# A graph-mixing layer with LayerNorm: all output pairs in one block, the last tiles on quarters in full fp32

## The chip, the cores and the metric

The kernel runs on 8 cores of one Trainium2 chip. Each core computes its own 16 of the 128 graphs and exchanges nothing with the others. The metric is the device time of the slowest core in microseconds. Cores 0 to 3 are on one die, 4 to 7 on the other. The engines are TensorE (PE), VectorE (DVE), ScalarE (ACT), GpSimd (POOL) and SyncE (SP), which issues most DMAs.

## The reference

`x` is 128 graphs of 64 nodes with 512 features, `adj` is one 64 x 64 mask for all of them, and there are four 512 x 512 weights.

```python
z_l, z_g, v = h @ W_lang.T, h @ W_grav.T, h @ W_V.T            # h = x
zn = z_l / max(norm(z_l), 1e-8)
A_l = max(zn @ zn.T, 0) * not_eye                               # per graph, 64 x 64
A_g = exp(-max(|z_g|^2 + |z_g|^2.T - 2 z_g @ z_g.T, 0) / (2 sigma^2)) * not_eye
K_l, K_g = row_stochastic(A_l * adj), row_stochastic(A_g * adj)
K = w_l * K_l + (1 - w_l) * K_g                                 # w_l = sigmoid(gate_logit)
out = (K @ v) @ W_O.T
result = layernorm(x + out)                                     # over 512 features, eps 1e-5
```

## The kernel before

A core's rows are two groups (g = 0, 1) of 512 rows, each of four tiles (t = 0 to 3) of 128 rows. A tile holds two graphs of 64 nodes. The weights of values and output are multiplied first (c = W_V.T W_O.T, in four parts), so that a tile's value is `v = h c`, one 128 x 512 product, and its output is `x + K v`.

Most products are made from operands split in two fp32r parts, a rounded one (`hi`) and its residual (`lo`), as three products: hi x hi, hi x lo, lo x hi. ScalarE writes `hi` when it evacuates a PSUM bank, DVE then writes `lo`. A value tile `("v", g, t)` takes 12 products of 512 columns (line 497); the last tile (1,3) is made in two halves of 256 columns, `("v", 1, 3, 0)` and `("v", 1, 3, 1)`.

The output bank is first *seeded* with the rows of `x` (ACT, `seed`, line 637); `K v` is then added by TensorE. There are three ways. `out_pair(g, t)` (line 525) takes tiles t and t + 1 at once in full fp32 on quarters (64 x 64) of the array; each graph is 64 rows of contraction and 64 rows of output. The host has exchanged the inner two of the four graphs in those pairs, so that row half 0 of the array holds the graphs of one output tile and row half 1 those of the other: the two row halves write two different banks. `out_job` (line 513) serves (1,2) and the first half of (1,3) with three full-array products of `kT_hi`, `kT_lo`, `v_hi` and `v_lo`, where `kT_hi` and `kT_lo` are block-diagonal and zero elsewhere. `last_out_job` (line 537) serves the second half of (1,3) in full fp32 on the whole array with `last_kT`, which GpSimd gathers (line 340), and `last_v`, which ScalarE evacuates in two pieces (line 614).

Behind each output tile comes LayerNorm: DVE takes statistics (line 879) and their aggregate (line 893), GpSimd makes the inverse root and the shift in batches (`scales`, lines 349 to 362), ScalarE normalises the tile (`normalise`, line 680) and SP stores it (line 288). The last tile has statistics per half (line 885); its first half is centred by DVE and scaled by ScalarE, its second normalised by DVE (line 919) and stored by SP (line 291). ScalarE adds LayerNorm's epsilon to the last tile through a term of its statistics (line 664).

The order is written out by hand for each engine, and every engine works strictly in its own order. A list `order` numbers the jobs, and semaphores count them: `ring_filled` (TensorE is done with a job), `hi_written` and `lo_written` (an evacuation), `seeded`, `out_ready`. Products that are not of a named bank go round four banks, ring0 to ring3. The two halves of `("v", 1, 3)` reuse the banks of `("v", 1, 1)` and `("v", 1, 2)`, so `take` makes TensorE wait for the evacuation of these first. The order of TensorE's last third is v(0,0) to v(0,3), v(1,0), the pairs (0,0) and (0,2), v(1,1), v(1,2), the pair (1,0), v(1,3,0), out(1,2), v(1,3,1), out(1,3,0), and the last half.

## Time and profile before

| | us |
|---|---|
| median of 3 runs (lowest, highest) | 103.64 (102.63, 104.26) |
| the profiled execution: its time | 103.03 |
| its span, first to last instruction of the slowest core (core 5) | 101.3 |
| spans of the 8 cores | 100.2 to 101.3 |
| PE busy, matmuls | 95.1 (94%) |
| DVE busy | 44.8 (44%) |
| ACT busy | 43.5 (43%) |
| POOL busy | 16.0 (16%) |
| mean granted TensorE clock, over the cores | 0.984 to 1.000 |

Time is the device's own figure for an execution; the span leaves out what lies around the first and the last instruction. Busy shares are means over the whole span. A matmul's duration in a row is longer than the distance to the next, since matmuls are pipelined: what a product costs TensorE is the distance between starts. In a row of the timeline, "x2" says how many records were merged, and what stands in brackets is the idle time just before and what ended it.

### The profile page before, as it was taken

The page shows a single profiled execution, that of the slowest core. Times are in us where ns is not written, and L with a number is a line of the kernel's source. Part 1 is how long each engine was busy: PE and PEld are TensorE (multiplying, and loading weights), DVE is VectorE, ACT ScalarE, POOL GpSimd, SP SyncE. Part 2 cuts the span into 40 slices and gives each one's busy share as a digit, 9 for nine tenths or more (in the row PEclk, how much of TensorE's full clock was granted, in tenths as well). Part 3 has the DMA queues.
Part 4 walks back from the last instruction along what each step waited for, and adds up shares of the span by engine and source line. Part 5 has one row for each costly group of instructions (what it writes and reads, how often), then busy time and mean ns, then how long its engine had stood idle before and what let it go on. Part 6 is the DMA issues. An engine that isn't in the chain of part 4 may idle for free.

```text
span 101.3 us, 2009 instructions; the slowest of 8 cores (100.2 to 101.3 us)
## 1 busy us (share of the span) xinstructions
PE 95.1 (94%) x660; PEld 78.2 (77%) x660; DVE 44.8 (44%) x100; ACT 43.5 (43%) x83; POOL 16.0 (16%) x54
## 2 busy tenths in 40 slices
PE   5999999999999999999999999999999999999900
PEld 5988888888888988888888898888888865858800
DVE  1072799045544880046100168223660067708860
ACT  2533244788766202245222430222742244777670
POOL 5000002000002028000000002800000013642830
PEclk9999999999999999999999999999999999999996
DMA  0898999999999000200030000020001200143164
GB/s 4 223 230 249 304 304 303 291 286 286 244 274 333 30 0 2 80 23 6 2 103 1 0 6 0 2 83 20 0 0 28 83 0 0 40 170 147 73 238 170
DMA packets 7930, 11.74 MB, mean 116 GB/s; under 512 B 1904, under 2 KB 2672, under 8 KB 7920
## 3 DMA queue, kind: packets, MB, share of 16 engines
q1 hardware_dynamic: 7488, 11.23, 37.2%
q10 hardware_dynamic: 432, 0.39, 1.3%
q8 instruction: 5, 0.08, 0.3%
q14 instruction: 5, 0.04, 0.1%
HBM read 9.50 MB, written 2.11 MB: 115 GB/s over the span
## 4 chain that ended last, share of the span: by engine, by line
PE 89%; DVE 2%; ACT 2%; issue 1%; POOL 1%; POOLq 1%; DVEq 0%; ACTq 0%
PE ring L415 22%; PE ring L497 19%; PE ring L398 11%; PE ring L434 9%; PE gram L549 8%; PE gram L415 5%; PE gram L409 4%; PE aux L415 3%; PE spare_bank L415 3%; PE ring L463 3%; PE gram L525 1%; PE gram L405 1%; PE aux L525 1%; ACT stage L680 1%; DVE stats L879 1%
## 5 line engine op out<-in xcount | busy, mean ns | idle before, releaser
L596 ACT ACTIVATE zT<-ring 128x512 f32<-128x512 f32 x12 | 7.2, 597 | 17.7 <-PE ring L415 16.0
L497 PE MATMUL ring<-w_hi,hT_hi 128*128 128x512 f32 (+1 forms) x36 | 13.4, 371 | 0.0
L497 PE MATMUL ring<-w_lo,hT_hi 128*128 128x512 f32 (+1 forms) x36 | 13.2, 365 | 0.0
L497 PE MATMUL ring<-w_hi,hT_lo 128*128 128x512 f32 (+1 forms) x36 | 13.1, 365 | 0.0
L780 DVE TENSOR_TENSOR w_lo<-stage,w_hi 128x512 fp32r<-128x512 f32 x16 | 10.5, 690 | 5.1 <-ACT w_hi L588 5.0
L415 PE MATMUL ring<-hT_hi,w_hi 128*128 128x512 f32 x32 | 12.6, 392 | 0.0
L415 PE MATMUL ring<-hT_hi,w_lo 128*128 128x512 f32 x32 | 12.5, 389 | 0.0
L415 PE MATMUL ring<-hT_lo,w_hi 128*128 128x512 f32 x32 | 12.5, 389 | 0.0
L776 DVE TENSOR_TENSOR w_lo<-ring,w_hi 128x512 fp32r<-128x512 f32 (+1 forms) x6 | 3.9, 648 | 17.4 <-ACT w_hi L596 17.4
L497 PEld LDWEIGHTS ring<-w_hi,hT_hi 128*128 128x128 f32 x36 | 6.8, 188 | 2.7 <-issue 1.6
L596 ACT ACTIVATE w_hi<-ring 128x512 fp32r<-128x512 f32 (+1 forms) x6 | 3.4, 563 | 12.1 <-PE ring L398 11.1
L588 ACT ACTIVATE w_hi<-stage 128x512 fp32r<-128x512 f32 x12 | 7.1, 625 | 3.2 <-DMA stage<-wT_grav 3.2
L549 PEld LDWEIGHTS gram<-zT 128*64 128x64 f32 x256 | 7.6, 138 | 0.7 <-issue 0.7
L549 PE MATMUL gram<-zT 128*64 128x64 f32 x256 | 7.9, 223 | 0.0
L497 PEld LDWEIGHTS ring<-w_hi,hT_lo 128*128 128x128 f32 x36 | 6.8, 188 | 1.1
L497 PEld LDWEIGHTS ring<-w_lo,hT_hi 128*128 128x128 f32 x36 | 6.8, 188 | 1.1
L787 DVE TENSOR_TENSOR hT_lo<-stage,hT_hi 128x512 fp32r<-128x512 f32 x8 | 5.3, 688 | 4.7 <-ACT hT_hi L592 4.7
L415 PEld LDWEIGHTS ring<-hT_hi,w_hi 128*128 128x128 f32 x32 | 6.0, 188 | 1.3
L415 PEld LDWEIGHTS ring<-hT_hi,w_lo 128*128 128x128 f32 x32 | 6.0, 188 | 1.3
L415 PEld LDWEIGHTS ring<-hT_lo,w_hi 128*128 128x128 f32 x32 | 6.0, 188 | 1.2
L596 ACT ACTIVATE stage<-ring 128x512 f32<-128x512 f32 x6 | 3.6, 592 | 6.5 <-PE ring L497 6.5
L398 PE MATMUL ring<-w_hi 128*128 128x512 f32 x16 | 6.3, 396 | 0.0
(151 smaller groups left out, 162.8 us busy)
## 6 DMA issues: line engine op xcount, KB each, us to landing
stage<-x SPq DMA_DIRECT2D x2, 1024.0 KB, 10.3
stage<-xT SPq DMA_DIRECT2D x7, 256.0 KB, 8.9
out<-stage SPq DMA_DIRECT2D x7, 256.0 KB, 2.0
stage<-wT_grav SPq DMA_DIRECT2D x4, 256.0 KB, 8.7
stage<-w_v SPq DMA_DIRECT2D x4, 256.0 KB, 5.7
stage<-wT_o SPq DMA_DIRECT2D x4, 256.0 KB, 8.0
stage<-wT_lang SPq DMA_DIRECT2D x3, 256.0 KB, 8.0
spread<-cols_dram SPq DMA_DIRECT2D x4, 128.0 KB, 2.8
```

Of the source, the lines that this page charges most:

```text
L398: last = pe.matmul(psum, a, b, start=(n == 1), stop=(n == 3 * len(pairs)))
L409: pe.matmul(gram_banks[0][:, 0:2 * P], rows_[:, 0:P], rows_, start=True, stop=True)
L415: last = pe.matmul(bank(("z", g, w, j)), a[w][:, c, j * P:(j + 1) * P], b[g][:, c, :], start=(c == 0 and n == 0), stop=(c == DC - 1 and n ...
L434: pe.matmul(bank(("z", g, w, j))[:, cols_], a[w][:, c, j * P:(j + 1) * P], b[g][:, c, cols_], start=start, stop=False, skip_group_check=j ...
L463: last = pe.matmul(bank(("z", g, w, j)), a[w][:, c, j * P:(j + 1) * P], b[g][:, c, :], start=False, stop=(n == 2), skip_group_check=j < DC ...
L497: last = pe.matmul(bank(name), a[g][:, c, tile], b[:, c, cols_], start=(c == 0 and n == 0), stop=(c == DC - 1 and n == 2))
L549: last = pe.matmul(gram[g][a * N:(a + 1) * N, t, w, :], zT[g][w][:, c, graph], zT[g][w][:, c, graph], start=(w == LANG and t == 0 and c == 0),
L588: act.activation(w_hi[w][:, c, :], stage[W_SLOT[w]][:, c, :], ACT.Copy).then_inc(w_hi_ready[w], 1)
L596: act.activation(dst, bank(name), ACT.Copy).then_inc(hi_written, 1)
L776: dve.tensor_tensor(dst, bank(name), hi_part.bitcast(F32), ALU.subtract).then_inc(lo_written, 1)
L780: dve.tensor_tensor(w_lo[w][:, c, :], stage[W_SLOT[w]][:, c, :], w_hi[w][:, c, :].bitcast(F32), ALU.subtract).then_inc(w_lo_ready[w], 1)
L787: dve.tensor_tensor(hT_lo[g][:, c, :], stage[XT_SLOT[g]][:, c, :], hT_hi[g][:, c, :].bitcast(F32), ALU.subtract).then_inc(h_lo_ready[g], 1)
```

## The change

All three pairs now stand in one block behind v(1,1). `out_job` no longer uses split parts: it takes, for each of the tile's two graphs, one full-fp32 product on a quarter of the array, with row half a of the contraction and row half a of the output, both in the tile's one bank. The same form serves the last half in its two pieces. out(1,2) moves behind both halves of v(1,3) and behind out(1,3,0). So the split parts of kT and of the last values go away, with the ScalarE and DVE instructions that wrote them, `last_kT` with GpSimd's gather, and three memsets at GpSimd's start. The normalise of (1,0) moves from ScalarE to DVE (`normalise_by_dve`), and SP waits for that one at its store; the epsilon of the last tile is added by DVE (`add_last_eps`); GpSimd takes tiles (1,0) and (1,1) as one batch of two; ScalarE's seeds of (1,2) and (1,3,0) change places.

```diff
-    BATCHES = ((0, 1), (1, 1), (2, 2), (4, 1), (5, 1))
+    BATCHES = ((0, 1), (1, 1), (2, 2), (4, 2))
...
-              ("out", 0, 0), ("out", 0, 1), ("out", 0, 2), ("out", 0, 3), ("v", 1, 1), ("v", 1, 2),
-              ("out", 1, 0), ("out", 1, 1), ("v", 1, 3, 0), ("out", 1, 2), ("v", 1, 3, 1), ("out", 1, 3, 0),
-              ("out", 1, 3, 1)]
+              ("v", 1, 1), ("out", 0, 0), ("out", 0, 1), ("out", 0, 2), ("out", 0, 3),
+              ("out", 1, 0), ("out", 1, 1), ("v", 1, 2), ("v", 1, 3, 0), ("v", 1, 3, 1), ("out", 1, 3, 0),
+              ("out", 1, 2), ("out", 1, 3, 1)]
...
-        last_kT = sb("last_kT", [P, P])
-        last_v = sb("last_v", [P, D // 2])
+        last_v = v_full[LAST[0]][:, LAST[1], HALVES[1]]
...
-                    sp.wait_ge(out_ready[g], t + 1)
+                    if (g, t) == (1, 0):
+                        sp.wait_ge(dve_out_ready, 1)
+                    else:
+                        sp.wait_ge(out_ready[g], t + 1 - g)
...
-            pool.memset(eps_mass[:, :], EPS_LN * D).then_inc(consts, 1)
             pool.memset(least_sum[:, :, :], EPS_DEG).then_inc(consts, 1)
-            pool.memset(kT_hi[:, :, :].bitcast(F32), 0.0).then_inc(consts, 1)
-            pool.memset(kT_lo[:, :, :].bitcast(F32), 0.0).then_inc(consts, 1)
-            pool.memset(last_kT[:, :], 0.0).then_inc(consts, 1)
-            pool.wait_ge(consts, 9)
+            pool.wait_ge(consts, 5)
...
-            gather_last_kT()
...
-                v_name = ("v",) + name[1:]
-                pe.wait_ge(kT_hi_ready, 2)
-                pe.wait_ge(kT_lo_ready, 2)
+                pe.wait_ge(kT_ready, g + 1)
                 pe.wait_ge(seeded, SEED_COUNT[name])
-                pe.wait_ge(hi_written, HI_COUNT[v_name])
-                for n, (a, b) in enumerate(((kT_hi, v_hi), (kT_lo, v_hi), (kT_hi, v_lo))):
-                    if n == 2:
-                        pe.wait_ge(lo_written, LO_COUNT[v_name])
-                    last = pe.matmul(bank(name), a[:, t - 2, :], b[:, t, cols_], start=False,
-                                     stop=(n == 2), skip_group_check=True)
+                pe.wait_ge(hi_written, HI_COUNT[("v",) + name[1:]])
+                for a in range(2):
+                    rows_a = slice(a * N, (a + 1) * N)
+                    last = pe.matmul(bank(name)[rows_a, :], kT_own[g][rows_a, t, :], v_full[g][rows_a, t, cols_],
+                                     start=False, stop=True, skip_group_check=True)
                 last.then_inc(ring_filled, 1)
...
-                pe.wait_ge(last_kT_ready, 2)
+                g, t = LAST
+                pe.wait_ge(kT_ready, g + 1)
                 pe.wait_ge(seeded, SEED_COUNT[name])
                 for i, piece in enumerate(LAST_PIECES):
                     pe.wait_ge(hi_written, HI_COUNT["v", *LAST, 1] + i)
-                    last = pe.matmul(bank(name)[:, piece], last_kT[:, :], last_v[:, piece], start=False, stop=True,
-                                     skip_group_check=True)
+                    for a in range(2):
+                        rows_a = slice(a * N, (a + 1) * N)
+                        last = pe.matmul(bank(name)[rows_a, piece], kT_own[g][rows_a, t, :], last_v[rows_a, piece],
+                                         start=False, stop=True, skip_group_check=True)
                 last.then_inc(ring_filled, 1)
...
             v_job(("v", 1, 0))
+            v_job(("v", 1, 1))
             out_pair(0, 0)
             out_pair(0, 2)
-            v_job(("v", 1, 1))
+            out_pair(1, 0)
             v_job(("v", 1, 2))
-            out_pair(1, 0)
             v_job(("v", 1, 3, 0))
-            out_job(("out", 1, 2))
             v_job(("v", 1, 3, 1))
             out_job(("out", 1, 3, 0))
+            out_job(("out", 1, 2))
             last_out_job()
...
-                if name[1:] in PAIRED:
-                    hi(name, v_full[name[1]][:, name[2], :])
-                else:
-                    hi(name, v_hi[:, name[2], columns_of(name)])
+                hi(name, v_full[name[1]][:, name[2], columns_of(name)])
...
             seed_behind_values(("out", 1, 1), ("v", 1, 0))
-            last_kT_part()
+            v_part(("v", 1, 1))
             normalise(0, 0)
-            seed_behind_output(("out", 1, 2), 0)
-            v_part(("v", 1, 1))
             normalise(0, 1)
             seed_behind_output(("out", 1, 3, 0), 1)
             v_part(("v", 1, 2))
+            seed_behind_output(("out", 1, 2), 0)
             normalise(0, 2)
+            v_part(("v", 1, 3, 0))
             normalise(0, 3)
             seed_behind_output(("out", 1, 3, 1), 2)
-            v_part(("v", 1, 3, 0))
-            normalise(1, 0)
             last_v_pieces()
             normalise(1, 1)
-            add_eps_to_last()
             normalise(1, 2)
             scale_first_half()
...
-                dve.wait_ge(stats_ready, i + halves)
-                if (g, t) == LAST:
-                    dve.wait_ge(eps_added, 1)
+                dve.wait_ge(stats_ready, i + 1 + (2 if i >= LATE else 0))
...
+            def add_last_eps():
+
+                i = GROUPS * TILES - 1
+                dve.wait_ge(stats_ready, i)
+                dve.tensor_scalar(stats[:, i, 0, 2:3], stats[:, i, 0, 2:3], EPS_LN * D, None,
+                                  ALU.add).then_inc(stats_ready, 1)
+
+            def normalise_by_dve():
+
+                dve.wait_ge(rstd_ready, TILES + 1)
+                dve.wait_ge(moments_ready, TILES + 1)
+                dve.tensor_scalar(rows[1][:, 0, :], bank(("out", 1, 0)), moments[:, TILES, 0:1], rstd[:, TILES:TILES + 1],
+                                  ALU.subtract, ALU.mult).then_inc(dve_out_ready, 1)
...
-                if t == 1:
-                    last_kT_part()
-            v_part(("v", 1, 2))
             statistics(1, 0)
             aggregate(1, 0)
             statistics(1, 1)
             aggregate(1, 1)
-            v_part(("v", 1, 3, 0))
+            normalise_by_dve()
+            half_statistics(0)
+            add_last_eps()
             statistics(1, 2)
             aggregate(1, 2)
-            add_late_eps()
-            half_statistics(0)
+            add_late_eps(LATE)
             half_statistics(1)
             aggregate(1, 3)
             centre_first_half()
```

How this moves the instructions is shown at three places. The first is TensorE's end, from behind v(1,0). L497 (now L479) are value products, of which the first of each job is shown, L525 (L504) pairs, L513 (L492) and L537 (L519) the other outputs. Before:

```order
L525 MATMUL gram<-stage,kT_own 64x512 [waits kT_ready,seeded,hi_written]
...
L525 MATMUL spare_bank<-stage,kT_own 64x512 x2
...
L497 MATMUL ring<-w_hi,hT_hi 128x512 [waits hi_written]
...
L525 MATMUL ring<-stage,kT_own 64x512 [waits kT_ready,seeded,hi_written]
...
L497 MATMUL ring<-w_hi,hT_hi 128x256 [waits hi_written]
...
L513 MATMUL gram<-w_hi,kT_hi 128x512 [waits kT_hi_ready,kT_lo_ready,seeded,hi_written]
L513 MATMUL gram<-w_hi,kT_lo 128x512
L513 MATMUL gram<-w_lo,kT_hi 128x512 [waits lo_written]
...
L513 MATMUL spare_bank<-w_hi,kT_hi 128x256 [waits kT_hi_ready,kT_lo_ready,seeded,hi_written]
L513 MATMUL spare_bank<-w_hi,kT_lo 128x256
L513 MATMUL spare_bank<-w_lo,kT_hi 128x256 [waits lo_written]
L537 MATMUL aux<-last_v,last_kT 128x128 [waits last_kT_ready,seeded,hi_written]
```

And now:

```order
L479 MATMUL ring<-w_hi,hT_hi 128x512 [waits hi_written]
...
L504 MATMUL gram<-stage,kT_own 64x512 [waits kT_ready,seeded,hi_written]
...
L504 MATMUL ring<-stage,kT_own 64x512 [waits kT_ready,seeded,hi_written]
...
L479 MATMUL ring<-w_hi,hT_hi 128x512 [waits hi_written]
...
L479 MATMUL ring<-w_hi,hT_hi 128x256 [waits hi_written]
...
L479 MATMUL ring<-w_hi,hT_hi 128x256 [waits hi_written]
...
L492 MATMUL spare_bank<-stage,kT_own 64x256 [waits kT_ready,seeded,hi_written]
L492 MATMUL spare_bank<-stage,kT_own 64x256
L492 MATMUL gram<-stage,kT_own 64x512 [waits kT_ready,seeded,hi_written]
L492 MATMUL gram<-stage,kT_own 64x512
L519 MATMUL aux<-stage,kT_own 64x128 [waits kT_ready,seeded,hi_written]
...
L519 MATMUL aux<-stage,kT_own 64x128 [waits hi_written]
```

The pair into ring stands directly behind the other two, and the product into gram for (1,2) is ahead of the very last ones, each output being two products of 64 rows.

The second place is ScalarE's order from the normalise of (0,0) on (L680, now L644, normalises; L596, now L578, evacuates; L637, now L609, seeds). Before:

```order
L680 ACTIVATE stage<-gram,shift,rstd 128x512 [waits shift_ready]
L637 ACTIVATE gram<-stage 128x512 [waits out_ready0,rows_loaded1]
L596 ACTIVATE stage<-ring 128x512 [waits ring_filled]
L680 ACTIVATE stage<-spare_bank,shift,rstd 128x512 [waits shift_ready]
L637 ACTIVATE spare_bank<-stage 128x256 [waits out_ready0,rows_loaded1]
L596 ACTIVATE w_hi<-ring 128x512 [waits ring_filled]
L680 ACTIVATE stage<-aux,shift,rstd 128x512 [waits shift_ready]
L680 ACTIVATE stage<-gram,shift,rstd 128x512 [waits shift_ready]
L637 ACTIVATE aux<-stage 128x256 [waits out_ready0,rows_loaded1]
L596 ACTIVATE w_hi<-ring 128x256 [waits ring_filled]
L680 ACTIVATE stage<-ring,shift,rstd 128x512 [waits shift_ready]
L614 ACTIVATE last_v<-ring 128x128 [waits ring_filled]
```

And now, from the evacuation of v(1,1):

```order
L578 ACTIVATE stage<-ring 128x512 [waits ring_filled]
L644 ACTIVATE stage<-gram,shift,rstd 128x512 [waits shift_ready]
L644 ACTIVATE stage<-spare_bank,shift,rstd 128x512 [waits shift_ready]
L609 ACTIVATE spare_bank<-stage 128x256 [waits out_ready0,rows_loaded1]
L578 ACTIVATE stage<-ring 128x512 [waits ring_filled]
L609 ACTIVATE gram<-stage 128x512 [waits out_ready0,rows_loaded1]
L644 ACTIVATE stage<-aux,shift,rstd 128x512 [waits shift_ready]
L578 ACTIVATE stage<-ring 128x256 [waits ring_filled]
L644 ACTIVATE stage<-gram,shift,rstd 128x512 [waits shift_ready]
L609 ACTIVATE aux<-stage 128x256 [waits out_ready0,rows_loaded1]
L593 ACTIVATE stage<-ring 128x128 [waits ring_filled]
L593 ACTIVATE stage<-ring 128x128
```

Before, v(1,1) is evacuated in the third row and v(1,2) in the sixth, with a normalise (spare_bank) and a seed between. Now v(1,1) is in the first row and v(1,2) in the fifth, behind two normalises (gram and spare_bank) and a seed. The normalise of ring3 is gone from between the evacuations.

The third place is DVE's order from the statistics of (1,0) on (L879, now L828; halves L885, now L834). Before:

```order
L879 BN_STATS stats<-ring 128x6 [waits ring_filled]
L893 BN_AGGR moments<-stats 128x2 [waits stats_ready]
L776 TENSOR_TENSOR w_lo<-ring,w_hi 128x256 [waits hi_written]
L879 BN_STATS stats<-gram 128x6 [waits ring_filled]
L893 BN_AGGR moments<-stats 128x2 [waits stats_ready]
L900 TENSOR_SCALAR var_eps<-moments 128x1 [waits moments_ready,var_ready]
L903 TENSOR_SCALAR minus_mean<-moments 128x1 [waits minus_mean_ready]
L885 BN_STATS stats<-spare_bank 128x6 [waits ring_filled]
L885 BN_STATS stats<-aux 128x6 [waits ring_filled]
```

And now:

```order
L828 BN_STATS stats<-ring 128x6 [waits ring_filled]
L840 BN_AGGR moments<-stats 128x2 [waits stats_ready]
L863 TENSOR_SCALAR stage<-ring,moments,rstd 128x512 [waits rstd_ready,moments_ready]
L834 BN_STATS stats<-spare_bank 128x6 [waits ring_filled]
L856 TENSOR_SCALAR stats<-stats 128x1 [waits stats_ready]
L828 BN_STATS stats<-gram 128x6 [waits ring_filled]
L840 BN_AGGR moments<-stats 128x2 [waits stats_ready]
L847 TENSOR_SCALAR var_eps<-moments 128x1 [waits moments_ready,var_ready]
L849 TENSOR_SCALAR minus_mean<-moments 128x1 [waits minus_mean_ready]
L834 BN_STATS stats<-aux 128x6 [waits ring_filled]
```

The two residuals (L776) are gone, the normalise L863 stands ahead of the first half's statistics, and the full tile (1,2), from gram, is now between the statistics of the two halves with its aggregate and two additions.

## Rows read from the trace of the kernel before

**Rows 1.** The page: busy time by engine, and the chain that ended last by engine.
```profile
PE 95.1 (94%) x660; PEld 78.2 (77%) x660; DVE 44.8 (44%) x100; ACT 43.5 (43%) x83; POOL 16.0 (16%) x54
...
PE 89%; DVE 2%; ACT 2%; issue 1%; POOL 1%; POOLq 1%; DVEq 0%; ACTq 0%
```

**Rows 2.** Timeline, TensorE at both pair blocks: start us, us, what [idle before].
```profile
81.79 0.39 PE L497 MATMUL ring<-w_hi,hT_lo 128*128 128x512 f32 x1
...
82.47 0.39 PE L497 MATMUL ring<-w_hi,hT_lo 128*128 128x512 f32 x1
...
82.79 0.65 PE L525 MATMUL gram<-stage,kT_own 64*64 64x512 f32 x2
...
82.80 0.65 PE L525 MATMUL spare_bank<-stage,kT_own 64*64 64x512 f32 x2
...
84.66 0.50 PE L497 MATMUL ring<-w_hi,hT_hi 128*128 128x512 f32 x1
...
90.01 0.39 PE L497 MATMUL ring<-w_hi,hT_lo 128*128 128x512 f32 x1
...
90.33 1.09 PE L525 MATMUL ring<-stage,kT_own 64*64 64x512 f32 x8
...
91.34 0.38 PE L497 MATMUL ring<-w_hi,hT_hi 128*128 128x256 f32 x1
...
91.57 0.28 PE L497 MATMUL ring<-w_lo,hT_hi 128*128 128x256 f32 x1
```

**Rows 3.** Timeline, statistics to normalise of tiles (0,0) and (0,1), then the evacuation.
```profile
83.98 0.70 DVE L879 BATCH_NORM_STATS2 stats<-gram 128x6 f32<-128x512 f32 x1 [1.15 <-PE spare_bank L525]
...
85.11 0.19 POOL L349 TENSOR_TENSOR var_eps<-moments,ln_eps 128x1 f32<-128x1 f32 x1 [1.63 <-DVE moments L893]
...
86.36 0.19 POOL L362 TENSOR_TENSOR shift<-minus_mean,rstd 128x1 f32<-128x1 f32 x1
...
86.65 0.78 ACT L680 ACTIVATE stage<-gram,shift,rstd 128x512 f32<-128x512 f32 x1 [1.79 <-POOL shift L362]
...
86.79 0.19 POOL L349 TENSOR_TENSOR var_eps<-moments,ln_eps 128x1 f32<-128x1 f32 x1 [0.23 <-issue]
...
88.59 0.77 ACT L680 ACTIVATE stage<-spare_bank,shift,rstd 128x512 f32<-128x512 f32 x1
...
89.51 0.39 ACT L637 ACTIVATE spare_bank<-stage 128x256 f32<-128x256 f32 x1
...
90.49 0.60 ACT L596 ACTIVATE w_hi<-ring 128x512 fp32r<-128x512 f32 x1 [0.60 <-PE ring L497]
```

**Rows 4.** Timeline and windows, the end: last value products to last store.
```profile
93.58 0.28 PE L497 MATMUL ring<-w_hi,hT_hi 128*128 128x256 f32 x1
...
94.31 0.69 DVE L879 BATCH_NORM_STATS2 stats<-gram 128x6 f32<-128x512 f32 x1
...
94.44 0.78 ACT L680 ACTIVATE stage<-ring,shift,rstd 128x512 f32<-128x512 f32 x1 [0.92 <-POOL shift L362]
...
94.88 0.28 PE L497 MATMUL ring<-w_hi,hT_lo 128*128 128x256 f32 x1
...
95.26 0.45 ACT L614 ACTIVATE last_v<-ring 128x128 f32<-128x128 f32 x2
...
95.67 0.43 DVE L885 BATCH_NORM_STATS2 stats<-spare_bank 128x6 f32<-128x256 f32 x1
...
95.68 0.68 PE L537 MATMUL aux<-last_v,last_kT 128*128 128x128 f32 x4 [0.16 <-ACT last_v L614]
...
96.47 0.43 DVE L885 BATCH_NORM_STATS2 stats<-aux 128x6 f32<-128x256 f32 x1 [0.37 <-PE aux L537]
...
98.08 0.54 DVE L919 TENSOR_SCALAR stage<-aux,moments,rstd 128x256 f32<-128x256 f32 x1 [0.21 <-POOL rstd L353]
...
98.70 0.33 SPq L291 DMA_DIRECT2D out<-stage  x1
...
98.50:99.00 0.50, 0.00 (x0) 0.00 (x0) 0.13 (x1) 0.08 (x1) 0.00 (x0) 1.00 0.99 377
```

More of the change, by code:

```diff
@@ L35, in adj_resnorm @@
     order += [("v", 0, 0), ("v", 0, 1), ("v", 0, 2), ("v", 0, 3), ("v", 1, 0),
[L36 to L38 removed]
+              ("v", 1, 1), ("out", 0, 0), ("out", 0, 1), ("out", 0, 2), ("out", 0, 3),
+              ("out", 1, 0), ("out", 1, 1), ("v", 1, 2), ("v", 1, 3, 0), ("v", 1, 3, 1), ("out", 1, 3, 0),
+              ("out", 1, 2), ("out", 1, 3, 1)]
     LAST = (1, TILES - 1)
[L40 removed]
     JOB = {name: i for i, name in enumerate(order)}
     HI_COUNT = {name: i + 1 for i, name in enumerate([n for n in order if n[0] != "out"])}
[L43 removed]
+    split_jobs = [n for n in order if n[0] == "c"]
     LO_COUNT = {name: i + 1 for i, name in enumerate(split_jobs)}
@@ L333, in norms @@
                                    ALU.mult).then_inc(norm_ready, 1)
-            def gather_last_kT():
-                t = LAST[1]
-                pool.wait_ge(kT_ready, 2)
-                for a in range(2):
-                    pool.tensor_copy(own(last_kT, a), kT_own[1][a * N:(a + 1) * N, t, :]).then_inc(last_kT_ready, 1)
-                pool.wait_ge(last_kT_ready, 2)
             norms(0)
             norms(1)
-            gather_last_kT()
             def variances(i, n):
@@ L373, in _ @@
                 scales(i, n)
-            pool.wait_ge(var_ready, LATE + 1)
-            inverse_root(LATE, 1, var_eps[:, LATE:LATE + 1])
-            shifts(LATE, 1)
+            for i in (LATE,):
+                pool.wait_ge(var_ready, i + 1)
+                inverse_root(i, 1, var_eps[:, i:i + 1])
+                shifts(i, 1)
             pool.wait_ge(moments_ready, LATE + 2)
@@ L624, in exps @@
                                    scale=scal[:, 7:8]).then_inc(exp_ready, 1)
-            def last_kT_part():
-                act.wait_ge(kT_ready, 2)
-                for a in range(2):
-                    act.activation(own(kT_hi, a, slice(0, 2)), kT_own[1][a * N:(a + 1) * N, 2:TILES, :],
-                                   ACT.Copy).then_inc(kT_hi_ready, 1)
             def seed(name):
@@ L866, in direct_kT @@
                                   ALU.add).then_inc(kT_ready, 1)
-            def last_kT_part():
-                for a in range(2):
-                    dve.wait_ge(kT_hi_ready, a + 1)
-                    dve.tensor_tensor(own(kT_lo, a, slice(0, 2)), kT_own[1][a * N:(a + 1) * N, 2:TILES, :],
-                                      own(kT_hi, a, slice(0, 2)).bitcast(F32),
-                                      ALU.subtract).then_inc(kT_lo_ready, 1)
             def statistics(g, t):
@@ L936, in _ @@
                     w_part(GRAV, 0)
-            dve.wait_ge(consts, 10)
+            dve.wait_ge(consts, 6)
             for a in range(2):
```

35 lines of the change are left out of this document (8 added, 27 removed).

## The prediction

> **What bounds the kernel now.** I read the page first. TensorE is busy for 94% of the span, and 89% of the chain that ended last is its own work, so TensorE's order fixes when most things can happen [rows 1]. Then I read the timeline from 82 us on, since everything ahead of the value product v(1,1) is issued as before on every engine that matters. Three facts are to be seen there.
>
> First, the price of a pair block. From the last full product of v(1,0) to the first of v(1,1) are 2.19 us with two pairs between, and from the last of v(1,2) to the first of v(1,3,0) are 1.33 us with one pair. So a pair costs 0.86 us, and one block 0.47 us beyond its pairs, of which 0.23 is the step any product takes. The two records that start 0.01 us apart also show that both row halves of the array work at once, one into gram and one into spare_bank [rows 2].
>
> Second, the normalisation behind the pairs is a serial relay. From the start of the statistics of out(0,0) to GpSimd's first step are 1.13 us, to ScalarE's normalise 2.67 us. GpSimd takes the next tile 1.68 us after the one before, whatever DVE does [rows 3].
>
> Third, the end. ScalarE's normalise of out(1,0) is directly ahead of the two evacuations of last_v, TensorE's last product follows them at 95.68, the last statistics come at 96.47, DVE's last write at 98.08 and the last store at 98.70 [rows 4]. The statistics of out(1,2) were already taken at 94.31, 1.36 us before the next ones [rows 4], so they delay nothing.
>
> **The change, step by step.** The sum is made against the profiled execution: 103.03 us, with a span of 101.3. The median of the three runs is 103.64, 0.6 above it.
>
> *Pairs in one block.* v(1,1) now follows v(1,0) without a switch. Full products come every 0.227 us (3 steps from 81.79 to 82.47; the 23 steps from 84.66 to 90.01 are that plus 0.13 after a switch) [rows 2]. The last product of v(1,1) starts at 82.47 + 12 x 0.227 = 85.19. Three pairs make 2.19 + 0.86 = 3.05, so v(1,2) starts at 88.24, its last product at 88.24 + 11 x 0.227 + 0.13 = 90.87, and v(1,3,0) at 91.10, where before it was 91.34. It also loses the slow first step (0.23 instead of 0.118) that it had behind a pair, and its last product starts at 91.10 + 11 x 0.118 = 92.40. The 0.118 is (94.88 - 93.58) / 11 [rows 2, 4]. TensorE could then start v(1,3,1) at 92.52, 1.06 us earlier than the 93.58 of before. The three full-array products of out(1,2), which stood between, are part of this; they return below.
>
> *What is late next.* v(1,3,1) reuses the bank of v(1,2), so it waits for ScalarE to evacuate that. The order of ScalarE now has normalise (0,0), normalise (0,1) and a 256-column seed ahead of this evacuation, and the first pair comes later by v(1,1). It starts at 85.19 + 0.32 = 85.51, its statistics 1.19 later at 86.70 [rows 2, 3], GpSimd at 87.83, its second tile at 89.51, and ScalarE's second normalise 1.54 behind that (86.65 - 85.11) at 91.05. The seed follows 0.92 later (89.51 - 88.59), at 91.97, and the evacuation some 0.36 behind it, at 92.33, for 0.60 us. With 0.1 us for the signal TensorE goes on at 93.05. That is a wait of **0.53 us** which the kernel before did not have: there this evacuation ran at 90.49, 0.48 behind the last product [rows 2, 3]. If GpSimd takes its second tile without the 0.43 us of spacing it shows, the wait shrinks to about 0.25; if ScalarE needs the seed's whole length it is 0.56. I take 0.53, as the nearest rows are the very same instructions.
>
> *The block at the end.* The last product of v(1,3,1) starts at 93.05 + 0.11 + 11 x 0.118 = 94.46. The switch costs a step of 0.118 plus the 0.09 seen at both pair blocks (0.32 - 0.23), so out(1,3,0) starts at 94.67. The trace has no row for a diagonal couple of quarters that write one bank. From below it takes what one pair of two banks takes, 0.86 us at 512 columns; from above twice that, if the two quarters do not overlap. I take the lower end, because in rows 2 both row halves run at once; the upper end is a rival. So out(1,3,0) takes 0.43 and out(1,2) starts at 95.10. Its statistics come 1.19 later, as at the first pair: 96.29. The statistics of half (1,3,0) are due at 95.45, ahead of that.
>
> *DVE's queue.* Behind the statistics of out(1,2) stand its aggregate and two small additions, and only then the last statistics: 1.36 us from 94.31 to 95.67 [rows 4]. TensorE's last pieces are done by about 96.6, so DVE decides: last statistics at 96.29 + 1.36 = 97.65 instead of 96.47, **+1.18 us**. From there to the last store nothing changes (1.61 to DVE's last write, 0.62 to the store's issue [rows 4]): 99.88.
>
> *Costed at nothing.* The normalise of out(1,0) moves to DVE, which waits there for GpSimd's double batch. GpSimd's fourth batch starts at 89.51 + 2 x 1.68 = 92.87 and its root is ahead of the shift, which comes 1.25 in (86.36 - 85.11 [rows 3]), so by 94.12, or a tenth or two later for two tiles at once. At 512 columns I have no row of this normalise; half of it takes 0.54 [rows 4], so it lies between 0.54 and 1.08 and ends by 95.3, ahead of the statistics due at 95.45. Queued behind it are exactly those, so beyond 0.15 us more it would be seen. The epsilon addition moves from ScalarE to DVE into the gap before 96.29. All residual subtractions of values and kT on DVE, the kT copies on ScalarE and the gather on GpSimd go away; none of them is on the new path. Without v(1,3,0)'s residual nothing is waited for there. The memsets removed at GpSimd's start lie ahead of a long idle stretch. Before it evacuates v(1,3,0), ScalarE has that of v(1,2) from 92.33 on (0.60), a seed of the same size and a normalise (0.77 [rows 3]), each starting about 0.1 before the one ahead of it ends: 94.0, and done by about 94.4, just ahead of 94.67, a margin of 0.2 us, the thinnest of all.
>
> *The stores.* The normalise of out(1,2) now waits for statistics of 96.29 instead of 94.31, and ends near 99.6. Its store of 256 KB is issued right ahead of the last one, which waits 0.1 us for the queue (an issue takes 0.33), and the two 128 KB halves share the DMA engines with it. The busiest half microsecond near the end moved 377 GB/s [rows 4], at which 256 KB take 0.7 us, so this costs between 0 and 0.7. I take 0.25 in all, since most of the big store is ahead.
>
> The sum: 1.18 + 0.25 = **+1.4 us**; 103.03 becomes 104.4, and on the median 105.0. What this measurement can tell from no change is about 2%, or 2.07 us, so the forecast is a little slower but inside that band.
>
> **The rivals.**
>
> *Same-bank quarters do not overlap (slower by more than 2%).* In rows 2 the two row halves that run together write two different banks, gram and spare_bank, never one. In the new products the two quarters lie in different row halves and write the upper and lower partitions of one bank. If they ran one after the other, out(1,3,0) would cost 0.43 more and out(1,2) 0.86 more: its statistics come 1.29 later and the sum is +2.7, 105.7 or 106.3 on the median. Nothing in the trace excludes it. It decides from the first such product on. For it speaks that the pairs were arranged over two banks; against it, that the partitions are disjoint. The Trainium skill, page "TensorEngine Tiling (Array Packing)", section Restrictions and Gotchas, says that different row tiles cannot access the same PSUM bank at the same time; by that rule this rival is the result and my forecast is not. I give the rival 0.13.
>
> *No wait at v(1,3,1).* If ScalarE reaches the evacuation by 91.9, TensorE keeps its 0.53 and the sum is 0.65 + 0.25 = +0.9: 103.9, or 104.5 on the median. For it: GpSimd's spacing varies with what it waits for. Against it: 0.5 us would have to vanish from a relay of which each row is measured. Chance 0.20.
>
> *TensorE alone sets the end (not slower).* Without the wait out(1,3,0) starts at 92.52 + 1.30 + 0.21 = 94.03, the last pieces at 94.03 + 0.43 + 0.86 = 95.32, and the last statistics 0.79 behind (96.47 - 95.68), at 96.11: 0.4 us earlier than before, 102.7 or 103.3 on the median. It holds only if the statistics of out(1,2) start by 96.11 - 1.36 = 94.75, so that DVE's queue is empty in time. TensorE's shorter chain speaks for it, DVE's order against it. Chance 0.04.
>
> **How the numbers follow.** Forecast 0.55, no wait 0.20, same-bank serial 0.13, TensorE alone 0.04; the remaining 0.08 is a margin that breaks (the evacuation of v(1,3,0), DVE's normalise), some +1.7 to +2.4. Predicted on the median: 105.0. The range is 103.5 to 106.4: below, the no-wait case of 104.5 less the 1.0 by which runs of the kernel before lie under their median; above, the stores' bound of 0.7 with a broken margin, which just reaches the serial case. Slower by over 2%: the serial case 0.13 and most of the broken margins, 0.19. Faster by over 2% (below 101.6) is in no case: 0.02. Within 2%: 0.79.
>
> **What would show it.** Right: v(1,2) starts near 88.2; TensorE idles about 0.5 us before v(1,3,1), released by ScalarE; out(1,2) takes 0.86; between the last two statistics DVE is busy without a gap; the last store is issued near 99.9. Wrong: out(1,2) takes 1.7 (serial quarters); no idle time before v(1,3,1); idle DVE ahead of the last statistics (TensorE decides); or a store that lands over 2.6 us after its issue.

## The result, and the profile after

| | kernel before | changed kernel |
|---|---|---|
| median of 9 executions, us | 103.05 | 103.92 |
| lowest, highest | 102.63, 104.26 | 103.72, 104.13 |
| profiled execution: time, span | 103.03, 101.3 | 103.91, 102.4 |
| span by core, median (lowest to highest) | 100.75 (100.2 to 101.3) | 102.0 (101.7 to 102.4) |
| issue of the last store by SP, median over the cores | 98.12 | 99.2 |

The ratio is 1.0089, with a 95% interval of 1.0070 to 1.0107: slower by 0.9%, clear of no change, and well inside 2%. Some executions of later comparisons ran with one die at a lower clock near 116 us; the ratios, and the times in the table of the runs, leave them out.

The page of the changed kernel, busy time and chain by engine, answers [rows 1]:

```profile
PE 94.9 (93%) x666; PEld 77.7 (76%) x666; DVE 44.1 (43%) x98; ACT 41.6 (41%) x79; POOL 13.5 (13%) x44
...
PE 87%; DMA 5%; DVE 1%; issue 1%; POOL 1%; POOLq 1%; ACT 0%; ACTq 0%; DVEq 0%
```

Every engine is busy for no longer than before; the time went into the order. On the slowest cores the span grew by 1.1 us (101.3 to 102.4), the time by 0.88 (103.03 to 103.91): what lies outside the span fell from 1.73 to 1.51 us. The timeline of the changed kernel from the pair block to the start of v(1,3,1) (start us, us, engine, line, what), which answers [rows 2, 3]:

```profile
85.49 0.65 PE L504 MATMUL gram<-stage,kT_own 64*64 64x512 f32 x2
...
86.68 0.70 DVE L828 BATCH_NORM_STATS2 stats<-gram 128x6 f32<-128x512 f32 x1 [4.07 <-PE spare_bank L504]
...
88.22 0.50 PE L479 MATMUL ring<-w_hi,hT_hi 128*128 128x512 f32 x1
...
89.06 0.19 POOL L343 TENSOR_TENSOR shift<-minus_mean,rstd 128x1 f32<-128x1 f32 x1
89.20 0.19 POOL L330 TENSOR_TENSOR var_eps<-moments,ln_eps 128x1 f32<-128x1 f32 x1
...
90.75 0.78 ACT L644 ACTIVATE stage<-spare_bank,shift,rstd 128x512 f32<-128x512 f32 x1 [0.62 <-POOL shift L343]
...
91.67 0.39 ACT L609 ACTIVATE spare_bank<-stage 128x256 f32<-128x256 f32 x1
...
92.00 0.58 ACT L578 ACTIVATE stage<-ring 128x512 f32<-128x512 f32 x1
...
92.39 0.28 PE L479 MATMUL ring<-w_hi,hT_lo 128*128 128x256 f32 x1
...
92.72 0.36 PE L479 MATMUL ring<-w_hi,hT_hi 128*128 128x256 f32 x1
```

The relay is there as the sum had it: statistics at 86.68, v(1,2) at 88.22, normalise, seed, evacuation of v(1,2), and only then v(1,3,1). But GpSimd took its second tile 0.14 us after the shift of the first, not 0.43, so the evacuation began at 92.00 and TensorE, which could have gone on at 92.51, did at 92.72: a wait of 0.2 us.

The end of the same timeline, which answers [rows 4]:

```profile
94.32 0.65 PE L492 MATMUL spare_bank<-stage,kT_own 64*64 64x256 f32 x4
...
94.80 1.03 PE L492 MATMUL gram<-stage,kT_own 64*64 64x512 f32 x4
...
95.66 0.60 PE L519 MATMUL aux<-stage,kT_own 64*64 64x128 f32 x8
95.94 0.70 DVE L828 BATCH_NORM_STATS2 stats<-gram 128x6 f32<-128x512 f32 x1 [0.16 <-PE gram L492]
...
97.31 0.43 DVE L834 BATCH_NORM_STATS2 stats<-aux 128x6 f32<-128x256 f32 x1
97.40 0.57 POOL L334 TENSOR_TENSOR rstd<-var_eps,minus_half 128x1 f32<-128x1 f32 x1 [3.33 <-DVE var_eps L847]
...
98.17 0.19 POOL L343 TENSOR_TENSOR shift<-minus_mean,rstd 128x1 f32<-128x1 f32 x1 [0.20 <-DVE moments L840]
98.31 0.56 POOL L334 TENSOR_TENSOR rstd<-moments,minus_half 128x1 f32<-128x1 f32 x1
98.45 0.78 ACT L644 ACTIVATE stage<-gram,shift,rstd 128x512 f32<-128x512 f32 x1 [2.44 <-POOL shift L343]
98.98 0.55 DVE L879 TENSOR_SCALAR stage<-aux,moments,rstd 128x256 f32<-128x256 f32 x1 [0.33 <-POOL rstd L334]
99.13 0.50 ACT L637 ACTIVATE stage<-stage,rstd 128x256 f32<-128x256 f32 x1
...
99.72 0.38 SPq L285 DMA_DIRECT2D out<-stage  x1
```

The diagonal quarters of out(1,2) take 0.86 us, from 94.80 to 95.66. Its statistics start at 95.94, the last ones 1.37 us later, and the last store is issued at 99.72. Several engines are at their limit there at once. GpSimd's last inverse root (the root, below) starts 0.14 behind the shift of (1,2). ScalarE has the normalise of (1,2) and right behind it the scaling of the first half, until 99.63. DVE's last write ends at 99.53, and SP issues the last store 0.42 us behind its issue of the store of (1,2), at 99.30. The chain that ended last, followed back from the last instruction, goes over GpSimd's root and shift of (1,2), the last root behind them, and ScalarE's scaling (start us, us, what); in the kernel before it came from DVE's last aggregate:

```profile
97.10 0.17 DVE var_eps L847
...
97.40 0.58 POOL rstd L334
...
98.17 0.18 POOL shift L343
...
99.13 0.50 ACT stage L637
```

### The profile page after: what moved, and what is told of

Same layout as the page of the kernel before. It is cut to its first block, busy times and chain, and to the rows that moved or that the text cites. A ratio compares the mean times of both kernels' runs of the same rounds, so it can differ in the third digit from the quotient of the medians.

```text
span 102.4 us, 1989 instructions; the slowest of 8 cores (101.7 to 102.4 us)
## 1 busy us (share of the span) xinstructions
PE 94.9 (93%) x666; PEld 77.7 (76%) x666; DVE 44.1 (43%) x98; ACT 41.6 (41%) x79; POOL 13.5 (13%) x44
## 4 chain that ended last, share of the span: by engine, by line
PE 87%; DMA 5%; DVE 1%; issue 1%; POOL 1%; POOLq 1%; ACT 0%; ACTq 0%; DVEq 0%
PE ring L479 22%; PE ring L397 21%; PE ring L380 11%; PE ring L416 8%; PE gram L531 8%; PE gram L397 5%; DMA stage<-wT_lang 5%; PE spare_bank L397 3%; PE aux L397 3%; PE ring L445 3%; PE gram L504 1%; PE gram L492 1%; PE ring L504 1%; PE aux L504 1%; DVE stats L828 1%
## 5 line engine op out<-in xcount | busy, mean ns | idle before, releaser
L578 ACT ACTIVATE zT<-ring 128x512 f32<-128x512 f32 x12 | 7.1, 596 | 17.8 <-PE ring L397 15.8
L479 PE MATMUL ring<-w_hi,hT_hi 128*128 128x512 f32 (+1 forms) x36 | 13.4, 371 | 0.0
L479 PE MATMUL ring<-w_lo,hT_hi 128*128 128x512 f32 (+1 forms) x36 | 13.2, 366 | 0.0
L479 PE MATMUL ring<-w_hi,hT_lo 128*128 128x512 f32 (+1 forms) x36 | 13.2, 366 | 0.0
L737 DVE TENSOR_TENSOR w_lo<-ring,w_hi 128x512 fp32r<-128x512 f32 x4 | 2.8, 692 | 14.4 <-ACT w_hi L578 14.4
L479 PEld LDWEIGHTS ring<-w_hi,hT_hi 128*128 128x128 f32 x36 | 6.8, 188 | 2.1 <-issue 1.0
L578 ACT ACTIVATE stage<-ring 128x512 f32<-128x512 f32 (+1 forms) x8 | 4.5, 566 | 7.9 <-PE ring L479 7.9
L479 PEld LDWEIGHTS ring<-w_hi,hT_lo 128*128 128x128 f32 x36 | 6.8, 188 | 1.1
L479 PEld LDWEIGHTS ring<-w_lo,hT_hi 128*128 128x128 f32 x36 | 6.8, 189 | 1.1
L578 ACT ACTIVATE w_hi<-ring 128x512 fp32r<-128x512 f32 x4 | 2.4, 597 | 11.1 <-PE ring L380 11.1
```

What stands on the lines that cost most here:

```text
L479: last = pe.matmul(bank(name), a[g][:, c, tile], b[:, c, cols_], start=(c == 0 and n == 0), stop=(c == DC - 1 and n == 2))
L578: act.activation(dst, bank(name), ACT.Copy).then_inc(hi_written, 1)
L737: dve.tensor_tensor(dst, bank(name), hi_part.bitcast(F32), ALU.subtract).then_inc(lo_written, 1)
```

## The experiments

All were compared with the kernel before on the same chip in five rounds. Times are medians; before stands at 102.94 to 103.18 in these comparisons. e7, e8 and e11 leave out a store and so a part of the output.

| run | us | ratio to before (95%) |
|---|---|---|
| e1, last statistics first | 104.10 | 1.0091 (1.0072, 1.0111) |
| e2, evacuation first | 103.90 | 1.0062 (1.0044, 1.0080) |
| e3, block only, first fitting | 104.22 | 1.0119 (1.0084, 1.0154) |
| e4, end only | 104.18 | 1.0100 (1.0077, 1.0123) |
| e5, block only, fitted | 103.10 | 1.0005 (0.9987, 1.0022) |
| e6, full tile first at the end | 103.33 | 1.0023 (1.0010, 1.0037) |
| e7, the change without store (1,2) | 103.55 | 1.0055 (1.0037, 1.0074) |
| e8, e3 without store (1,2) | 103.50 | 1.0040 (1.0022, 1.0057) |
| e11, before without store (1,2) | 103.07 | 1.0002 (0.9976, 1.0028) |
| e12, block only, waits moved (as e9) | 103.29 | 1.0021 (1.0002, 1.0041) |
| e10, e9 with last_v first | 103.70 | 1.0082 (1.0050, 1.0114) |

**e1: is it DVE's queue?**

```diff
             statistics(1, 2)
+            half_statistics(1)
             aggregate(1, 2)
             add_late_eps(LATE)
-            half_statistics(1)
             aggregate(1, 3)
```

> The changed kernel, with DVE's last statistics (second half of tile (1,3)) directly behind the statistics of tile (1,2), ahead of that tile's aggregate and its two additions. Queue theory (what stands on DVE between the two statistics is what costs): the last statistics start at 96.5 instead of 97.3 and their aggregate at 97.5 instead of 97.85, so 0.35 us is won, 103.6 against 103.9. Relay theory (the output of (1,2) comes too late for the whole chain aggregate, root, shift on GpSimd, normalise and scale on ScalarE, which is as long as DVE's): nothing is won, within 0.15 us of the changed kernel, since GpSimd's root for (1,2) starts 0.15 us later and the last root waits behind its shift.

Nothing was won: 1.0091. The timeline of e1 (the slowest core is another one, so distances count, not times):

```profile
95.67 0.70 DVE L828 BATCH_NORM_STATS2 stats<-gram 128x6 f32<-128x512 f32 x1 [0.16 <-PE gram L492]
96.29 0.41 DVE L834 BATCH_NORM_STATS2 stats<-aux 128x6 f32<-128x256 f32 x1
...
97.17 0.21 DVE L840 BATCH_NORM_AGGREGATE moments<-stats 128x2 f32<-128x12 f32 x1
...
98.03 0.19 POOL L343 TENSOR_TENSOR shift<-minus_mean,rstd 128x1 f32<-128x1 f32 x1 [0.20 <-POOL rstd L334]
98.17 0.56 POOL L334 TENSOR_TENSOR rstd<-moments,minus_half 128x1 f32<-128x1 f32 x1
...
98.99 0.50 ACT L637 ACTIVATE stage<-stage,rstd 128x256 f32<-128x256 f32 x1
...
99.58 0.38 SPq L285 DMA_DIRECT2D out<-stage  x1
```

The last statistics follow those of (1,2) by 0.62 us instead of 1.37. The last store is still issued 3.91 us behind the statistics of (1,2), where the changed kernel had 3.78. DVE's last aggregate now stands at 97.17, 1.0 us ahead of the last root at 98.17, and that root still starts 0.14 us behind the shift of (1,2): here the relay alone sets it. (It is 0.13 us longer than in the changed kernel, as the last statistics now stand ahead of its aggregate.) The queue theory falls, at least as the only cause.

**e6: the relay of (1,2), with the queue kept.** DVE's order was `statistics(1, 2)`, `aggregate(1, 2)`, `add_late_eps`, both halves, `add_last_eps`; ScalarE evacuated v(1,2) and seeded (1,2) ahead of the seed of (1,3,0); on TensorE:

```diff
-            out_job(("out", 1, 3, 0))
             out_job(("out", 1, 2))
+            out_job(("out", 1, 3, 0))
             last_out_job()
```

> The changed kernel with out(1,2) ahead of out(1,3,0) on TensorE, and DVE's order to match: statistics of (1,2), aggregate, the two additions, then both halves and the epsilon. The statistics of (1,2) can start 0.43 us earlier; the last statistics on DVE start at 97.2 instead of 97.3, since the first half now stands behind the full tile. Relay theory (what ends late is the chain of (1,2) over GpSimd's root and shift and ScalarE's normalise and scale): the last stores are issued 0.2 to 0.35 us earlier and the store of (1,2) 0.4 us earlier, 103.6 against 103.9. Queue theory: within 0.1 us of the changed kernel.

```profile
95.42 0.70 DVE L828 BATCH_NORM_STATS2 stats<-gram 128x6 f32<-128x512 f32 x1 [0.75 <-PE gram L492]
...
97.13 0.41 DVE L834 BATCH_NORM_STATS2 stats<-aux 128x6 f32<-128x256 f32 x1
...
97.92 0.78 ACT L644 ACTIVATE stage<-gram,shift,rstd 128x512 f32<-128x512 f32 x1 [1.99 <-POOL shift L343]
...
98.06 0.56 POOL L334 TENSOR_TENSOR rstd<-moments,minus_half 128x1 f32<-128x1 f32 x1 [0.23 <-DVE moments L840]
98.71 0.51 ACT L637 ACTIVATE stage<-stage,rstd 128x256 f32<-128x256 f32 x1
...
99.34 0.33 SPq L285 DMA_DIRECT2D out<-stage  x1
```

1.0023: some 0.65% back from the change's 1.0089, by the order of two jobs and what follows it. The statistics of (1,2) start 0.5 us earlier than in the changed kernel (95.42, was 95.94), and the last issue follows them by 3.92 us. That is nearly e1's 3.91, but by another path. Here the last root waits 0.23 us for DVE's last aggregate, on all eight cores, as 1.71 us lie between the two statistics; DVE's queue sets the last issue, and ScalarE's path over the normalise of (1,2) and the scaling behind it ends 0.04 us ahead (ScalarE's own store is issued at 99.30). So the relay binds alone in e1, and both paths bind in e6. Both begin at the statistics of (1,2), and the end moved with these: it is the late output of (1,2) that the end hangs on. The last issue, as the median over the cores, fell by 0.4 us (99.2 to 98.8), a little more than the 0.2 to 0.35 expected, and the stretch from there to the end of the span by less than 0.1 (2.72 to 2.66). This edit also takes away TensorE's wait, as e2 does, so some 0.2 of it is that term. Beyond e2 it still gained 0.4%, and the two intervals do not overlap.

**e2: TensorE's wait.**

```diff
             normalise(0, 1)
-            seed_behind_output(("out", 1, 3, 0), 1)
             v_part(("v", 1, 2))
+            seed_behind_output(("out", 1, 3, 0), 1)
```

> The changed kernel, with ScalarE's evacuation of v(1,2) one place earlier, ahead of the seed of (1,3,0). Both theories: the wait of TensorE ahead of v(1,3,1) goes away (92.72 becomes 92.52) and everything behind it, statistics of (1,2) first, comes 0.2 us earlier: 103.7 against 103.9. If TensorE's wait had cost nothing (the end set by another engine's own order from earlier on), nothing changes.

The timeline of e2 has the first product of v(1,3,1) in its place in the 0.12 us cadence, without a wait:

```profile
92.48 0.28 PE L479 MATMUL ring<-w_hi,hT_lo 128*128 128x256 f32 x1
92.60 0.28 PE L479 MATMUL ring<-w_hi,hT_hi 128*128 128x256 f32 x1
```

1.0062 against 1.0089 for the change and 1.0091 for e1 on the same chip: 0.2 to 0.3 us, with intervals that just overlap. That is the measured size of the wait, though not clear of the noise.

**e3 and e4: one part of the change each.** e4 is the changed kernel with the pairs in two places again; e3 is the kernel before with the block alone. In both the other engines' orders are fitted; in e3 ScalarE takes last_v ahead of the normalise of (1,0). On TensorE e3 is:

```diff
+            v_job(("v", 1, 1))
             out_pair(0, 0)
             out_pair(0, 2)
-            v_job(("v", 1, 1))
+            out_pair(1, 0)
             v_job(("v", 1, 2))
-            out_pair(1, 0)
```

> The changed kernel with the pairs in two places again, as in the kernel before (two pairs behind v(1,0), the third behind v(1,2)); the end in full fp32 on quarters, with out(1,2) near last, stays. If the end is what costs: 103.9, within 0.15 us of the changed kernel (TensorE loses 0.35 us on the second block, but no longer waits 0.2 us for ScalarE), 0.9 us slower than before. If the single block is what costs: as fast as the kernel before, 103.0.

> The kernel before with only the pairs moved into one block behind v(1,1), and the orders of ScalarE, DVE and GpSimd's batches fitted to it; out(1,2) and the halves of (1,3) stay as before, with split parts, out(1,2) ahead of v(1,3,1). If the cost lies in the end (both theories), the block alone is a gain: v(1,3,1) can start 0.35 us earlier than before, 0.2 to 0.35 us faster than the kernel before, 102.7 against 103.0. If the late normalisations that one block brings are what costs, it is slower than before by the 0.9 us of the change or a good part of it.

e4 behaves as its first expectation says, that the end is what costs: 1.0100, all of the change's cost without the block. e3 was a miss, 1.0119 where a gain was expected. Its timeline, and below it the windows of its end (stretch, length, busy shares, granted clock, DMA share, GB/s):

```profile
92.77 0.40 PE L513 MATMUL gram<-w_hi,kT_lo 128*128 128x512 f32 x1
...
93.29 0.47 PE L513 MATMUL gram<-w_lo,kT_hi 128*128 128x512 f32 x1
...
98.75 0.89 SPq L291 DMA_DIRECT2D out<-stage  x1
...
98.50:99.00 0.50, 0.00 (x0) 0.00 (x0) 0.17 (x1) 0.12 (x1) 0.00 (x0) 1.00 0.96 356
99.00:99.50 0.50, 0.00 (x0) 0.00 (x0) 0.00 (x0) 0.00 (x0) 0.00 (x0) 0.53 0.96 356
```

TensorE waited for a residual, 0.52 us from 92.77 to 93.29 where a step is 0.23, which took the block's lead. But on the slowest core the last store was issued at 98.75, as in the kernel before (98.70 [rows 4]), and the span still ended 1.0 us later, at 102.3. The issue itself took 0.89 us where it took 0.33, and the DMA engines were busy for 94% or more from 98.5 to 100. Over the cores, the median from last issue to end is 2.6 us in the kernel before, 2.7 in the changed one and 3.4 in e3; the last issue itself has its median at 98.12, 99.2 and 98.45. So of the 1.2 us by which e3's median span grew, 0.9 lies behind the last issue and 0.3 ahead of it, the size of the wait.

**e7, e8, e11: the stores.** Each leaves out the store of tile (1,2), 256 KB.

```diff
-                    if (g, t) == LAST:
+                    if (g, t) in (LAST, (1, 2)):
                         continue
```

> The changed kernel without the store of tile (1,2), whose rows are then missing from the output. Store theory (that tile's 256 KB, issued 0.4 us ahead of the last halves, delay their landing): 0.15 to 0.4 us faster than the changed kernel, and from the last issue to the end of the span 2.4 us instead of 2.7. If the stores cost nothing: same as the changed kernel.

> The kernel with the block alone (order of ScalarE as in the run before of that name) without the store of tile (1,2), whose rows are then missing. There the last store was issued at 98.75, as in the kernel before, but the span ended 1.0 us later. Store theory (stores of (1,1), (1,2) and both halves, 768 KB issued within 1.5 us, fill the DMA engines and SP's queue): without 256 KB of them the time falls by 0.6 to 1.0 us, to 103.2 to 103.6. Clock or other causes: it stays at 104.2.

> The kernel before without the store of tile (1,2), whose rows are then missing from the output: the control for the two kernels without that store. There the store is issued 1.05 us ahead of the last, so the store theory expects little: 0 to 0.2 us faster than the kernel before, against 0.3 from the changed kernel and 0.7 from the block alone. If leaving out any 256 KB near the end gave 0.3 or more here too, those two gains would say nothing of a pile-up made by the change.

The store is worth nothing in the kernel before (1.0002), 0.3% in the changed kernel (1.0055 from 1.0089) and 0.8% in e3 (1.0040 from 1.0119). In e3 the intervals lie apart, so there the pile-up at the end is real, and the order makes it. In the changed kernel they just overlap; the trace of e7 has the last issue by SP 3.65 us behind the statistics of (1,2) instead of 3.78, and 2.5 us from there to the end instead of 2.7 (medians). In the window of the changed kernel the DMA engines have nothing from 98.5 to 100 and are full from 100.5 to 101.5:

```profile
99.00:99.50 0.50, 0.00 (x0) 0.00 (x0) 0.50 (x1) 0.50 (x2) 0.00 (x0) 1.00 0.00 0
...
100.50:101.00 0.50, 0.00 (x0) 0.00 (x0) 0.00 (x0) 0.00 (x0) 0.00 (x0) 1.00 0.96 356
101.00:101.50 0.50, 0.00 (x0) 0.00 (x0) 0.00 (x0) 0.00 (x0) 0.00 (x0) 1.00 0.97 342
```

**e5, e9, e10, e12: can the block be had for nothing?** e5 fits the block to its stores: DVE normalises (0,2), ScalarE normalises (1,0) ahead of last_v, DVE adds the last epsilon.

> The kernel with the block alone, its stores spread and its wait taken away: DVE normalises tile (0,2), so that ScalarE normalises (1,0) ahead of last_v; ScalarE evacuates v(1,2) directly behind the normalise of (0,1); DVE adds the last epsilon. Out(1,2) and (1,3) stay in split parts as in the kernel before. If the block's gain on TensorE is real and only the stores and the residual's wait hid it: v(1,3,1) starts 0.35 us earlier than before, stores of (1,0) to (1,2) are issued 0.5 us earlier than in the kernel before, 0.3 us faster than it, 102.8 against 103.1. If one block costs for another reason, it stays above 103.5.

1.0005: 1.1% better than e3, and no better than the kernel before. From last issue to end it takes 2.5 us. The timeline shows a new wait, for the seed of (1,2), and with it v(1,3,1) at 93.79:

```profile
93.01 0.47 PE L519 MATMUL gram<-w_hi,kT_hi 128*128 128x512 f32 x1 [0.38 <-ACT gram L643]
```

e9 takes that wait away. e10 is e9 with ScalarE's normalise of (1,0) behind its evacuations of last_v. The edit of e9 against e5:

```diff
             normalise(0, 0)
-            normalise(0, 1)
-            v_part(("v", 1, 2))
             seed_behind_output(("out", 1, 2), 0)
+            v_part(("v", 1, 2))
+            normalise(0, 1)
```

> The fitted block kernel of the last call, in which TensorE waited for the seed of (1,2) and started v(1,3,1) at 93.8, with ScalarE's order changed to normalise (0,0), seed of (1,2), evacuation of v(1,2), normalise (0,1). If the block's gain on TensorE was hidden by waits alone: out(1,2) starts at 92.5, v(1,3,1) at 93.2 (93.58 in the kernel before), the last store is issued 0.3 us earlier than before and the time is 0.1 to 0.4 us below the kernel before. If the later normalisations take it back (ScalarE has more to do behind v(1,3,0) and reaches last_v late, or the stores pile up): within 0.1 us of the kernel before.

> The same, with ScalarE's normalise of (1,0) behind the evacuation of last_v instead of ahead of it. If last_v on ScalarE is what binds, 0.1 to 0.3 us faster than the run before of this call; if the stores bind (that of (1,0) is issued 0.8 us later), up to 0.5 us slower.

> The same kernel as e9, whose comparison with the kernel before gave no interval. Its profile showed v(1,3,1) 0.3 to 0.5 us earlier than in the kernel before, but the span ended 3.1 us after the last store's issue instead of 2.6. If the stores take the gain back, the time is within 0.2 us of the kernel before; if that one profile was unlucky, it is 0.2 to 0.4 us below it.

e9 has no interval, as only two of its executions count, 102.98 and 103.07; repeated as e12 it stands at 1.0021. The third product of out(1,2) still waits for the residual, in e9 by 0.3 us (0.55 from 92.16 where a step is 0.23):

```profile
92.16 0.40 PE L519 MATMUL gram<-w_hi,kT_lo 128*128 128x512 f32 x1
...
92.71 0.47 PE L519 MATMUL gram<-w_lo,kT_hi 128*128 128x512 f32 x1 [0.16 <-DVE w_lo L783]
```

With (1,0) normalised behind last_v (e10) it is 1.0082, 0.6% more by the exchange of two rows, as the second of its two expectations said. On cores 4 to 7 the way from last issue to end has its median at 3.2 us, where e12 has 2.9 there, which speaks for late stores again; no run left out a store of e10. So no version tried here beats the kernel before. The 0.24 us that one block saves on TensorE was followed, in the changed kernel, e3, e5 and e9, by a wait of 0.2 to 0.55 us, and in e3 and e10, and less surely in the changed kernel, by stores that pile up.

## Why the prediction missed where it did

The time of 103.92 lies in the range, and slower within 2% was the forecast, but it was sized too large. Predicted were +1.4 us and 105.0; measured are +0.9 and 103.92, and the interval of the ratio (up to 1.0107) excludes the forecast's 1.013. Of the 1.1 us between, 0.6 is the base: the median of three executions, 103.64, became 103.05 over nine. Against that base 105.0 is +1.95 us, more than twice what was measured. The other 0.5 is the sum, on the slowest cores: the last statistics came 0.84 us later than before and not 1.18, the last issue followed them 0.18 later and not at the old distance, the stores took 0.08 more and not 0.25, and 0.22 went away outside the span.

- *One block.* Right to 0.02 us: v(1,2) at 88.22 (88.24), the last pair ends and the products resume as the three steps said.
- *The wait at v(1,3,1).* Right mechanism, mis-sized: 0.2 us instead of 0.53. This is the step that failed most. The row of the kernel before with 0.43 us between shift and next batch was taken as the price of that step ("whatever DVE does"), although the timeline of the kernel before has such a step at 0.14 (94.16 to 94.30); the text named the smaller wait as 0.25 and chose the larger. How long the step is goes with GpSimd's own program, as the last section shows.
- *The diagonal quarters.* Right: 0.86 us for 512 columns, 0.48 for 256 with the first step. The same-bank rival falls. The Trainium skill, page "TensorEngine Tiling (Array Packing)", section Restrictions and Gotchas, says that different row tiles cannot access one PSUM bank at the same time; here they did, on disjoint partitions, and their times overlapped. The Trainium skill, page "PSUM — Partial Sum Buffer", section "PSUM bank collisions raise a hardware error", says that two engines may access one bank together in different quadrants; for two writes of TensorE it repeats the rule on row tiles, and the error it reports as measured is that of two row tiles in one bank and one quadrant. The two products here lie in different quadrants, and the trace shows 0.86 us for them, what a pair over two banks takes.
- *"So DVE decides."* The distance was right (1.37 us, forecast 1.36), the cause incomplete. e1 took 0.75 us of it away and won nothing; e6 lengthened it and won 0.65%. What binds in the changed kernel is the relay behind the late output of (1,2): from its statistics to the last issue 3.78 us, against 4.39 with slack in the kernel before (98.70 - 94.31 [rows 4]). In e1 the relay binds alone, at 3.91; in e6, where the relay has its start earlier, DVE's queue ties with it, at 3.92. The sum came out close by luck, because both chains end within 0.1 us of each other: an aggregate at 97.85 allows a root 0.36 later (97.07 to 97.43 in the kernel before), at 98.21, and the relay let it start at 98.31. The count had followed DVE and GpSimd, and had the normalise of (1,2) on ScalarE, but not the scaling queued behind it.
- *From the last statistics to the last issue.* "Nothing changes" missed by 0.18 us: 2.41 instead of 2.23. Some 0.06 is the last root behind the shift of (1,2), the rest SP, which still issues the store of (1,2); without that store (e7) the issue comes 0.13 us earlier.
- *The stores.* Forecast 0.25; the way from last issue to end grew by 0.08 us on the slowest cores and by some 0.14 as the median over the cores (2.6 to 2.7 us). Leaving a store out gave 0.3% in the changed kernel, not clear of the noise, and nothing in the kernel before. Right in kind, about twice too large.
- *Costed at nothing.* DVE's normalise of (1,0) took 0.81 us from 93.69 to 94.50, and nothing waited. But what lies outside the span was put at nothing too, and fell by 0.2 us: time less the longest span has its median at 1.5 us in the changed kernel and in e1, e2, e4, e6 and e7, and at 1.7 to 1.8 in the kernel before and in e3, e5, e8 and e10 to e12. All of the first lack, among other instructions, three memsets, `eps_mass` and the gather; no run takes these away alone, so which of it counts is open.

Of the rivals, "no wait" (+0.9 us) has the measured size, but by luck: there was a wait of 0.2, and the 0.2 outside the span was in no sum; "TensorE alone sets the end" is excluded, as TensorE was done 1 us ahead of the last statistics.

Three things stay open. What in GpSimd's program makes a step 0.14 or 0.43 us was not tried. The loss of e3 was split by e8 only in part: 0.8% is stores, the rest has the size of its wait but was not isolated from it. And no run has out(1,2) on quarters where it stood before, ahead of v(1,3,1), so what the place costs and what the form of the product costs is not told apart; e6 gives back 0.65% of the 0.89%, and 0.23% stays.

## What to carry to other kernels

The last full tile costs more at the end than the last half: behind it stand all its own steps, each on another engine, and its whole store. Before a job is moved toward the end, add up from its statistics to its store, on every engine, and compare with the job that is last now; one chain found is not the only chain. Saving a mode switch early on TensorE is worth its 0.24 us only if the evacuations, normalisations and stores behind it do not come later by more.

## What the runs showed that was not expected

- The last issue of a DMA by SP takes 0.33 us in the kernel before, and 0.74 to 1.16 us on four of the eight cores of e3. Full DMA engines are not enough for that: on core 2 of e3 they were busy for 97% or more from 98.0 to 100.0 and the issue at 98.52 took 0.33 us. The cause was not found.
- In the half microseconds near the end in which a core's DMA engines were full they moved 330 to 389 GB/s (kernel before, changed kernel, e3), so 256 KB take 0.7 to 0.8 us there.
- GpSimd's step from a shift to the next batch goes with its program and not with when DVE delivers. In the changed kernel the first such step is 0.14 us and the second 0.43 (90.46 to 90.89), on all eight cores, and about the same in e1, e2, e4, e6 and e7. e3, e5, e8, e9 and e12, with the same batches but the old memsets and gather, have 0.42 to 0.46 and then 0.14. e4 has its pairs in the old places and still the new steps.
- In e3, e5 and e9 the aggregate of (1,1) starts 1.17 us behind its statistics instead of 0.8, and the residual behind it in turn; the cause was not found.
